# V's weights issued in the last four steps of the odd slots of a transformer layer, conversions thinned to make room

### What does this kernel compute?

```python
def attn(x, W_Q, W_K, W_V, W_O):          # 16 heads of 128, 2048 positions, model width 2048
    q = einsum('bsd,hed->bhse', x, W_Q);  k = ...W_K;  v = ...W_V
    scores = einsum('bhse,bhme->bhsm', q, k) / sqrt(128)
    scores = where(causal, -1e9, scores)
    z = einsum('bhsm,bhme->bhse', softmax(scores), v)
    return einsum('bhse,hde->bsd', z, W_O)

def ffn(x, A, B, Wr, br):                 # 8 experts of rank 64, the best one is taken
    probs = softmax(x @ Wr.T + br)
    y = einsum('neo', (x @ A) , B) / 64   # per expert
    return y[argmax(probs)] * max(probs)

x = x + attn(layernorm(x));  x = x + ffn(layernorm(x))
```

### What does the change do?

In an even slot, steps 0 to 2 no longer issue the last three pieces of V's weights. In an odd slot up to 11, steps 12 to 15 issue two pieces each (before: two in step 12, one in each of 13 to 15), so all eight are out by step 15. Steps 0 to 2 of the even slots from 2 on now issue cast pieces instead, and in every slot the second cast piece of a step is issued only at odd steps. The cast pieces then end in slot 10 instead of slot 9.

```diff
                     if h % 2 == 0:
-                        if h and h < 14 and k < 3:
-                            load_v(h // 2 + 1, 5 + k)
-                        elif 3 <= k < 7:
+                        if 3 <= k < 7:
                             load_qk(2 * h + 4, k - 3)
                         elif 8 <= k < 12:
                             load_qk(2 * h + 5, k - 8)
                         elif pieces < 96:
                             load_wo(pieces)
                             pieces += 1
-                            if pieces < 96:
+                            if k % 2 and pieces < 96:
                                 load_wo(pieces)
                                 pieces += 1
                     else:
@@
                         elif k >= 12 and h < 12:
-                            if k == 12:
-                                load_v((h + 3) // 2, 0)
-                            load_v((h + 3) // 2, k - 11)
+                            load_v((h + 3) // 2, 2 * (k - 12))
+                            load_v((h + 3) // 2, 2 * (k - 12) + 1)
                         elif pieces < 96:
                             load_wo(pieces)
                             pieces += 1
-                            if pieces < 96:
+                            if k % 2 and pieces < 96:
                                 load_wo(pieces)
                                 pieces += 1
```

### What does the profiler show before the change?

How to read it: one execution, slowest core, us unless ns; L and a number is a source line. 1 busy time by engine, 2 the same in 40 slices (tenths; PEclk the granted TensorE clock), 3 DMA queues, 4 the chain that set the end, 5 groups by cost and what they waited for, 6 DMA issues and landing times.

```text
span 1387.0 us, 26133 instructions; the slowest of 8 cores (1375.9 to 1387.0 us)
## 1 busy us (share of the span) xinstructions
PE 1305.1 (94%) x8256; PEld 762.3 (55%) x8256; DVE 758.9 (55%) x1600; ACT 573.5 (41%) x1218; POOL 253.9 (18%) x523
## 2 busy tenths in 40 slices
PE   2997999999999999989999999999789999999998
PEld 2663665566566556646655664565444444444443
DVE  3944546545654655555465556655665445544445
ACT  2543445544554554545455456555543101111010
POOL 2213221111121111212111001100001223233122
PEclk9999999999999999999999999999999999999999
DMA  9909999999999999999898569853985776786863
GB/s 234 305 25 122 112 135 134 132 142 115 140 132 120 137 131 128 119 127 141 117 132 129 98 91 153 132 108 78 186 159 144 155 171 150 135 146 137 154 122 137
DMA packets 396148, 189.47 MB, mean 137 GB/s; under 512 B 329680, under 2 KB 379600, under 8 KB 393968
## 3 DMA queue, kind: packets, MB, share of 16 engines
q1 hardware_dynamic: 345920, 114.74, 49.9%
q0 software_dynamic: 50096, 73.07, 32.6%
HBM read 121.18 MB, written 28.84 MB: 108 GB/s over the span
## 4 chain that ended last, share of the span: by engine, by line
PE 80%; DMA 6%; DVE 5%; ACT 4%; issue 4%; SPq 1%; POOL 0%; DVEq 0%; ACTq 0%; POOLq 0%
PE acc L377 27%; PE sc L439 15%; PE acc L366 14%; PE sc L397 7%; PE acc L414 6%; PE sc L456 4%; DVE negm L571 3%; ACT pbig L739 3%; DMA pT<-pbig 2%; DMA xst<-x 2%; PE acc L476 2%; PE sc L476 2%; DMA wvp<-wv 1%; ACT xnb L705 1%; PE sc L401 1%
## 5 line engine op out<-in xcount | busy, mean ns | idle before, releaser
L377 PE MATMUL acc<-xnT,wqk 128*128 128x512 bf16 x2048 | 465.1, 380 | 2.3 <-ACT zs L727 2.3
L571 DVE TENSOR_REDUCE negm<-sc 128x1 f32<-128x1024 f32 (+7 forms) x256 | 241.7, 985 | 201.4 <-PE sc L397 186.6
L377 PEld LDWEIGHTS acc<-xnT,wqk 128*128 128x128 bf16 x2048 | 196.6, 98 | 223.3 <-issue 7.9
L366 PE MATMUL acc<-wvp,xnT 128*128 128x256 bf16 x2048 | 254.1, 279 | 15.0 <-DMA wvp<-wv 15.0
L739 ACT ACTIVATE pbig<-sc,nmx 128x1024 bf16<-128x1024 f32 (+7 forms) x256 | 234.9, 924 | 73.0 <-DVE nmx L574 72.4
L366 PEld LDWEIGHTS acc<-wvp,xnT 128*128 128x128 bf16 x2048 | 199.0, 100 | 49.0 <-issue 19.8
L439 PE MATMUL sc<-woT,zin 128*128 128x512 bf16 x900 | 204.0, 379 | 0.0
L397 PE MATMUL sc<-kT,qT 128*128 128x512 bf16 (+3 forms) x640 | 161.7, 350 | 17.4 <-ACT pbig L739 14.6
L414 PE MATMUL acc<-pT,vs 128*128 128x256 bf16 x1024 | 135.3, 276 | 11.5 <-DMA pT<-pbig 8.8
L439 PEld LDWEIGHTS sc<-woT,zin 128*128 128x128 bf16 x900 | 87.9, 98 | 105.3
L565 DVE TENSOR_REDUCE nmx<-sc 128x1 f32<-128x256 f32 (+7 forms) x128 | 96.5, 754 | 73.4 <-PE sc L401 73.2
(11 more groups left out here) (81 smaller groups left out, 1108.7 us busy)
## 6 DMA issues: line engine op xcount, KB each, us to landing
xst<-x SPq DMA_DIRECT2D x15, 1024.0 KB, 16.0
out<-xt POOLq DMA_DIRECT2D x60, 256.0 KB, 3.8
xt<-x POOLq DMA_DIRECT2D x52, 256.0 KB, 11.4
woT<-wo POOLq DMA_DIRECT2D x64, 128.0 KB, 6.0
wqk<-wq POOLq DMA_DIRECT2D x60, 128.0 KB, 4.1
zd<-zs SPq DMA_DIRECT2D x120, 64.0 KB, 3.4
wvp<-wv POOLq DMA_DIRECT2D x56, 128.0 KB, 4.4
wqk<-wk POOLq DMA_DIRECT2D x56, 128.0 KB, 3.9
```

Of the source, the lines that this page charges most:

```text
L366: mm = pe.matmul(acc[b][:, 0:256], xnT[:, j, dc, c:c+128], wvp[:, dc, :], start=(dc == 0), stop=(dc == DC-1))
L377: mm = pe.matmul(acc[b][:, 0:512], wqk[:, n % 3, dc, :], xnT[:, j, dc, :], start=(dc == 0), stop=(dc == DC-1))
L571: then_own(dve.tensor_reduce(negm[:, r, c:c+1], sc[n % 3][:, 0:min(1024, keys - 1024 * c)], axis=AX.X, op=ALU.max, negate=True))
```

### What were the times without the change?

| | us |
|---|---|
| measured time, median of 3 | 1392.32 (1390.77 to 1392.74) |
| the profiled execution's own time | 1388.49 |
| its span on the slowest core | 1387.0 |
| TensorE matmuls busy | 1305.1 (94%) |
| VectorE busy | 758.9 (55%) |
| ScalarE busy | 573.5 (41%) |
| GpSimd busy | 253.9 (18%) |
| spans of the eight cores | 1375.9 to 1387.0 |

### What was expected?

The prediction took TensorE to bound the attention stretch, no other engine bounding it at the five waits. Its terms, -12.6 + 2 + 1 - 1, gave about -10.6 us: 1381.5 us, range 1377 to 1389.

### What happened to the run time?

Change in run time: +0.69%.

The changed kernel takes 1399.83 us (median of 6 runs, 1396.19 to 1406.39) beside 1392.53 us of the kernel before in the same runs: slower, ratio 1.0069, 95% interval [1.0046, 1.0093]. The profiled execution took 1399.94 us with a span of 1398.4 us. The span is the time from the first to the last instruction of a core. In the experiments, five of the thirteen executions of the kernel before fell into a slower state, with a clearly lower clock on one die, and are left out of its median and of the ratios.

What follows compares the result with a forecast made beforehand.

Steps and rivals of the forecast that it cites:

- the waits for V's weights: At the first projection of V of a pair, 200 to 1010 us: all five TensorE waits should go, -12.6 us.
- the term of +1 us for the DMA transposes: Eight pieces in four steps load the DMA while the probabilities' transposes run; waits there only 3.1 us, so +1 us allowed.
- the clock term: A little TensorE clock may return in stretches with a wait for V's weights (0.98, beside it 1.00): -1 us.
- The rival that the prediction named: Denser burst delays transposes in every odd slot some 4 us beyond slack, six times: about 1404 us; slower given 0.05.
- The cast pieces: Conversions of the output weights and two expert matrices last a slot longer and move nothing on the path.
- The exponentials: ScalarE's exponentials, already 11.6 us of waits in fifteen places, lose the slack that TensorE's stalls gave: +2 us.

### Why was the prediction wrong?

**The main cause.** The changed kernel is 0.7% slower (1399.83 beside 1392.53 us), where a time 10.6 us shorter than before was forecast. A slot is one attention head in 16 steps. The eight converting pieces of V's weights, now all issued in the last four steps of an odd slot, hold up the DMA transposes of the probabilities of those same steps. The product of probabilities and V in step 2 of the next slot needs them and has no time to spare, so TensorE waits there in nearly every even slot: 19.7 us a core, where it was 2.9 us. With V's pieces moved alone and the cast pieces left in place, this wait is 19.0 us and the kernel is slower, ratio 1.0126 [1.0035, 1.0217]. With half of V's bytes in the same issues, the other half left unread, it is 0.3 us (1368.53 us). With the burst kept and only this product computed three steps later it is 0.1 us, and the kernel is faster than the one before (1382.54 us, ratio 0.9953 [0.9919, 0.9988]).

**Right: the waits for V's weights go.** The prediction took off 12.6 us for five waits on the slowest core. From 200 us on they are gone on all eight cores (75.9 us summed over the cores, or 9.5 us a core, before), and only the first pair's stays, as said.

**Wrong: the term of +1 us for the DMA transposes.** This is the step that failed. The prediction read 3.1 us of waits for transposes on nearly full DMA engines as a sign of room. It was the opposite. On all eight cores together 27 such waits, in 48 even slots, stood at the product of step 2, 0.85 us each on average (0.78 and 0.64 us on the slowest core): transposes that already landed just after TensorE was ready. In the third slot of the slowest core TensorE reaches that product some 5 us after the transpose that it needs is issued; the transpose landed in 5.5 us before and in 10.3 us after, and TensorE waited 0.78 and 6.01 us. A small wait says that the slack is used up there: 4.8 us of later landing cost 5.2 us of waiting. The term measured +16.8 us a core (19.7 less 2.9), not +1.

The Trainium skill ("DMA: Bandwidth & Descriptors", section "Issuing engines are not separate DMA queues") says that transfers started by SyncE, ScalarE and GpSimd end up on the same 16 DMA engines and interleave. This trace agrees: the transposes are issued by SyncE, V's pieces by GpSimd, and both became slower together (V's pieces land in 7.5 us instead of 4.4 us in the median).

**Wrong: the sign of the clock term.** The prediction gave 1 us back for the clock; instead it cost more. The same matmuls are busy 6.9 us longer on the mean of the eight cores (1304.45 instead of 1297.53 us; in either kernel the traces of two cores lack some records). An estimate from the mean granted clock of the eight cores, which counts idle time too, gives 12.8 us of span lost before ((1 - 0.99075) x 1380.8) and 23.0 us after ((1 - 0.9835) x 1391.9). The new waits are longer than those they replace. Before, the 38 waits for V's weights of all cores averaged 2.0 us, and matmuls slower than at the full clock followed about 10 of them; after, the 47 waits at the product average 3.4 us, and slowed matmuls followed about 41. With that product three steps later, where these waits are gone, the mean clock is 0.990 again, as it was before (0.991). The stretch around the product in the third slot shows it, on the slowest core of each kernel (busy us of each engine with counts, then the granted clock, the DMA share and GB/s); before:

```profile
238.00:250.00 12.00, 9.34 (x55) 4.72 (x52) 7.71 (x19) 7.16 (x16) 2.11 (x4) 1.00 1.03 175
```

After:

```profile
238.00:250.00 12.00, 6.90 (x28) 3.54 (x29) 3.82 (x9) 3.87 (x10) 2.11 (x4) 0.72 1.09 173
```

In the same 12 us the clock is 0.72 instead of 1.00, a mix of its two levels, 1.2 and 2.4 GHz. The nine matmuls of the product take 2.08 instead of 1.14 us, and the sixteen of the projection behind it 4.98 instead of 3.62 us. The Trainium skill ("TensorE: Matmul & The Clock Gate", section "Part 1: The HAM clock gate") says that the array's clock follows how busy the engine has lately been; this stretch agrees, with 6.01 us of idle time ahead of the slowed matmuls.

**The sum.** The mean span of the cores grew by 11.1 us. The waits of TensorE, over the whole timelines, grew by 4.0 us of it: +16.8 us at the product, -9.8 us for V's weights, -3.3 us at one product near 135 us, in the first slot, and about +0.3 us elsewhere. Nearly all of the rest is the 6.9 us by which the matmuls became longer. So by waiting time alone the change would have cost some 4 us; the longer waits cost their own length and then the lower clock behind them.

**The rival that the prediction named** came true: transposes delayed beyond their slack by the burst of every odd slot. It priced them at 4 us each in six slots; they were 3.4 us on average. Its 1404 us came out 4 us above the 1399.83 us measured, and a slower kernel had been given a chance of 0.05. Its mechanism is the measured one, but that its time came so near is partly luck: it counted 24 us of new waits where 16.8 us came, and left out the slower matmuls, 6.9 us.

**The cast pieces** (the further converting transfers) were said to move nothing on the path. In the change as made they do no harm: with V's pieces moved alone the wait at the product of step 2 is 19.0 us, nearly the same as 19.7 us. The thinned casts even took a wait away that the prediction did not count: at the product near 135 us it went from 4.1 to 0.7 us a core, with the casts moved alone it is 0.8 us, with V's pieces moved alone 3.8 us. With the casts moved alone, V's last three pieces, between which they then stand, came late instead: 25.8 us of waits for V's weights a core, 1405.04 us, ratio 1.0122 [1.0066, 1.0178]. Each half of the change is slower by itself.

**The exponentials** were to take 2 us back; the waits for ScalarE's large tiles did not grow (11.6 us before, 10.7 us after on the slowest cores). They did not grow either where both stalls of TensorE are gone: 11.2 us with half of V's bytes.

### What carries over to other kernels?

When a transfer is moved earlier, list what else the DMA carries in the steps where it lands, and for each of those the time from issue to landing beside the time until its reader is ready. A wait of half a microsecond at a reader is a sign that its slack is used up, not that it has room. Then move the reader as well: here a product placed three steps later turned a change that cost 0.7% into one that gained 0.5%, each beside the kernel before in its own runs.

### What did the runs show of the hardware?

- The landing time of a transpose of 9 blocks (of 128 by 128, third slot, slowest core of each run) went from 5.5 to 10.3 us with eight converting pieces in the four steps around it instead of five; with the eight pieces at half their bytes and the same number of packets it was 6.5 us. The issue of the transpose ahead of it on SyncE's queue took 3.57, 4.29 and 1.90 us, so in these rows a transpose loses time on its queue as well as on its way.
- Waits can cost more than their own length: on the mean of the cores the waits of TensorE grew by 4.0 us, while its matmuls took 6.9 us longer at a granted clock of 0.984 instead of 0.991.
